# Token stage of a two-layer transformer kernel: input loads one batch further ahead, buffer fills and value halves reordered

## The diff under test

Four edits, all around the first token stage. The load of rows and context for batch n+3 is issued in batch n, between the stores of K and Q; before, the load for batch n+2 was issued at the top of batch n. The four fills of the key head buffers leave the start of the stage and go, one per batch, beside the fills of the query head buffers in batches 0 to 3. GpSimd makes the halves of the late values of batch n at the end of its batch n and no longer in batch n+1 after the context's low half. The stage no longer ends with a wait for the stores of the late keys and values: their semaphores outlive the stage, and VectorE waits for them in the attention, after its first two groups of maxima.

```diff
-    CONSTS = 7 + SLOTS
+    CONSTS = 7
             sp.dma_start(scr["mask"], row[:]).then_inc(m_out, 16)
+            load(2)
             for n in range(B):
-                if n + 2 < B:
-                    load(n + 2)
                 for k, ready in ((KK, kl_ready), (QQ, ql_ready)):
                     sp.wait_ge(ready, DC * (n + 1))
                     sp.dma_start(scr["qk"][n, k]..., pk[n % 2][:, k]).then_inc(qk_out[n % 2], 16)
+                    if k == KK and n + 3 < B:
+                        load(n + 3)
...
-                    sp.wait_ge(set_done, CONSTS + hb + 1)
+                    sp.wait_ge(set_done, CONSTS + 2 * (hb + 1))
...
             for p in range(2):
                 sp.wait_ge(qk_out[p], 32 * (B // 2))
-                sp.wait_ge(lk_out[p], 16 * (B // 2))
-                sp.wait_ge(lv_out[p], 16 * (B // 2))
...
-            for s in range(SLOTS):
-                pool.memset(heads.k[s][:], NSC).then_inc(set_done, 1)
             for n in range(B):
...
                 if n + 2 < B:
                     inverse(n + 2)
+                late_values(n)
                 if n < SLOTS:
+                    pool.memset(heads.k[n][:], NSC).then_inc(set_done, 1)
                     pool.memset(heads.q[n][:], MC).then_inc(set_done, 1)
-                if n > 0:
-                    late_values(n - 1)
-            late_values(B - 1)
... phase_attention, VectorE
             for G in range(LA):
                 for p in range(NPAIR):
                     top(G, p)
+            for out in late_out:
+                dve.wait_ge(out, 16 * (B // 2))
```

More of the change, by code:

```diff
@@ L196, with phase_first @@
 FIRST_LOADS = 3
-def phase_first(nc, c, w, scr, vall, heads, pk, w16, late):
+def phase_first(nc, c, w, scr, vall, heads, pk, w16, late, lk_out, lv_out):
     wraw, wl16 = late.take([P, DC, 2, D]), late.take([P, 2, DC, 2, D], F16)
@@ L218, in phase_first @@
     const_in, w_in, m_in, m_out = c.sem("const_in"), c.sem("w_in"), c.sem("m_in"), c.sem("m_out")
-    x_in, c_in, qk_out, lk_out, lv_out = ([c.sem(f"{n}{p}") for p in range(2)]
-                                          for n in ("x_in", "c_in", "qk_out", "lk_out", "lv_out"))
+    x_in, c_in, qk_out = ([c.sem(f"{n}{p}") for p in range(2)] for n in ("x_in", "c_in", "qk_out"))
     (wraw_in, wraw_ready, wlh_ready, wll_ready, lbias_in, lbias_ready, lk_ps, lkh_ready, lkl_ready, lv_ps, lvf_ready,
@@ L818, in _, with phase_attention @@
                 project(QQ, psQ, q_ps, ql_ready)
-def phase_attention(nc, c, causal, scr, vall, oall, heads, extra, spare, prep):
+def phase_attention(nc, c, causal, scr, vall, oall, heads, extra, spare, prep, late_out):
     LA = 2
@@ L2493, in build @@
         ew_in = kept.enter_context(nc.semaphore("ew_in"))
+        lk_out, lv_out = ([kept.enter_context(nc.semaphore(f"{n}{p}")) for p in range(2)] for n in ("lk_out", "lv_out"))
         xs_out = [kept.enter_context(nc.semaphore(f"xs_out{p}")) for p in range(4)]
@@ L2511, in build @@
                   {"x_src": a["x"], "c_src": a["ctxT"], "qk": qk0, "mask": mask, "lk": lk, "lv": lv}, vall, heads, pk,
-                  w16, Arena(wall, 6 * EW))
-            phase("a0", phase_attention, False, {"qk": qk0, "mask": mask}, vall, oall, heads, Arena(wall, arena.at), spare, prep)
+                  w16, Arena(wall, 6 * EW), lk_out, lv_out)
+            phase("a0", phase_attention, False, {"qk": qk0, "mask": mask}, vall, oall, heads, Arena(wall, arena.at), spare, prep,
+                  lk_out + lv_out)
             phase("t1", phase_second,
@@ L2518, in build @@
             phase("a1", phase_attention, True, {"qk": qk1, "mask": None, "ew": ew, "ew_to": ew_to, "ew_in": ew_in},
-                  vall, oall, heads, Arena(wall, arena.at), None, None)
+                  vall, oall, heads, Arena(wall, arena.at), None, None, ())
             y_tile = walled.enter_context(nc.sbuf_tensor("rows", [P, 4 * TT * D * 2], F16))
```

## The program it belongs to

```python
kh = ctx @ Wk.T + bk;  vh = ctx @ Wv.T + bv;  qh = layernorm(x) @ Wq.T + bq   # layer 1, 16 heads
x = x + softmax(mask(qh @ kh.T / 4)) @ vh @ Wo.T + bo
x = x + causal_self_attention(layernorm(x));  x = x + mixture_of_experts(layernorm(x))
K2 = ctx @ Wk2 + bk2;  V2 = ctx @ Wv2 + bv2                                   # layer 3, one head
x = x + (softmax(layernorm(x) @ Wq2 @ K2.T) / 16) @ V2;  x = x + gated_ffn(x)
```

## Where the time went without the edit

| | before |
|---|---|
| median of 3 runs | 1998.21 us (1998.17 to 1999.44) |
| profiled execution, its own time / its span | 1994.08 us / 1992.3 us |
| PE, DVE, ACT, POOL busy over the span | 87%, 64%, 54%, 30% |
| PE busy, 40 to 60 us | 20.00 of 20 us |
| PE busy, 60 to 120 us | 45.95 of 60 us |
| PE busy, 140 to 160 us | 12.51 of 20 us |
| DMA, 40 to 160 us | about 180 GB/s |

### Its profile

One profiled execution on the slowest core, in us unless ns is written; L12 is line 12 of the kernel. 1 busy time (PEld: TensorE's weight loads), 2 busy tenths in 40 slices (PEclk: granted clock), 3 DMA queues, 4 the chain that ended last, 5 costly groups with the idle time before them and its releaser, 6 DMA issues. The chain is left out here.

```text
span 1992.3 us, 40145 instructions
## 1 busy us (share of the span) xinstructions
PE 1726.0 (87%) x13889; PEld 1062.1 (53%) x13890; DVE 1278.9 (64%) x2266; ACT 1083.9 (54%) x2089; POOL 587.8 (30%) x492
## 2 busy tenths in 40 slices
PE   6885988899989799999778399999999837999997
PEld 4551222222267444444467288888888714665555
DVE  5556888899656577777358545555555446676763
ACT  4442877788835267777544144444444324555652
POOL 5433399880043023333247600000000042232000
PEclk9996999999999889999877599999999968999999
DMA  5552366651034312211433311111111151222100
GB/s 176 192 172 100 116 205 204 202 168 52 1 109 125 93 39 78 60 50 33 158 123 116 132 39 48 48 48 47 43 48 48 53 174 53 85 78 83 41 12 22
DMA packets 105412, 182.99 MB, mean 92 GB/s; under 512 B 16424, under 2 KB 78016, under 8 KB 101440
## 3 DMA queue, kind: packets, MB, share of 16 engines
q1 hardware_dynamic: 98560, 163.41, 25.0%
q0 software_dynamic: 6144, 16.79, 2.6%
q10 hardware_dynamic: 576, 1.05, 0.1%
HBM read 107.01 MB, written 69.74 MB: 89 GB/s over the span
## 5 line engine op out<-in xcount | busy, mean ns | idle before, releaser
L1178 DVE TENSOR_REDUCE a_nm<-a_psS 128x2 f32<-128x1024 f32 (+1 forms) x384 | 434.0, 1175 | 63.2 <-PE a_psS L1028 52.3
L1158 ACT ACTIVATE a_prob<-a_psE 128x512 f32<-128x512 f32 (+2 forms) x660 | 337.1, 562 | 101.6 <-PE a_psE L1050 97.5
L1050 PE MATMUL a_psE<-wall 50*128 50x512 f16 (+3 forms) x1024 | 282.0, 349 | 31.4 <-DMA wall<-a_nrow 19.0
L1028 PE MATMUL a_psS<-wall 49*128 49x512 f16 (+4 forms) x1024 | 264.5, 361 | 38.6 <-PEq L2484 18.0
L1788 ACT ACTIVATE rows<-ex_psH,ex_b 128x256 f32<-128x256 f32 x312 | 130.8, 470 | 215.2 <-PE ex_psH L1819 215.2
L1819 PE MATMUL ex_psH<-ex_xT,wall 128*128 128x256 f16 x1872 | 231.5, 274 | 7.0 <-issue 3.6
L1833 PE MATMUL ex_psY<-wall,ex_hl 128*128 x1872 | 229.8, 273 | 1.5 <-DVEq L1735 0.4
L1050 PEld LDWEIGHTS a_psE<-wall 50*128 50x128 f16 x1024 | 75.0, 95 | 261.6 <-ACT a_prob L1158 109.3
L1819 PEld LDWEIGHTS ex_psH<-ex_xT,wall 128*128 x1872 | 182.3, 98 | 33.5 <-issue 12.1
L1833 PEld LDWEIGHTS ex_psY<-wall,ex_hl 128*128 128x128 f16 x1872 | 179.3, 98 | 32.1 <-issue 11.0
L1746 DVE CAST ex_hl<-rows 128x512 f16<-128x512 f32 x156 | 66.7, 427 | 181.0 <-ACT rows L1788 179.2
(11 more groups left out here) (278 smaller groups left out, 3058.3 us busy)
## 6 DMA issues: line engine op xcount, KB each, us to landing
s_qk<-wall SPq DMA_DIRECT2D x32, 512.0 KB, 3.1
wall<-s_qk SPq DMA_DIRECT2D x128, 128.0 KB
xall<-in_w SPq DMA_DIRECT2D x16, 1024.0 KB, 12.0
s_ew<-xall SPq DMA_DIRECT2D x16, 1024.0 KB, 9.2
wall<-s_ew SPq DMA_DIRECT2D x14, 1024.0 KB, 10.2
rows<-s_xs SPq DMA_DIRECT2D x39, 256.0 KB, 2.6
s_ys<-ex_yo SPq DMA_DIRECT2D x39, 256.0 KB, 2.2
t_xin<-in_x SPq DMA_DIRECT2D x16, 512.0 KB, 4.7
```

The source lines that it names most:

```text
L1028: last = pe.matmul(psS[:, bank, col:col + n], Q6[s][at:at + SROWS, pr, t * P:(t + 1) * P], K6[s][at:at + SROWS, pr, 0:n], start=True, stop ...
L1050: last = pe.matmul(psE[unit % NE][:, col:col + w], K6[s][at:at + EROWS, pr, t * P:(t + 1) * P], Q6[s][at:at + EROWS, pr, S - w:S], start=T ...
L1158: act.activation(prob_of(unit)[:, 0:w], psE[unit % NE][:, 0:w], ACT.Exp, scale=ESC).then_inc(p_ready, 1)
L1178: dve.tensor_reduce(nm[G % NM_BUF][:, t, :, i], psS[:, at:at + 2, 0:n], axis=AX.X, op=ALU.max, negate=True).then_inc(s_free, 1)
```

## On the chip

Faster: a run takes 1.5% less time than it did.

| | before | after |
|---|---|---|
| median | 1998.19 us (1997.58 to 1999.44, 4 runs) | 1969.51 us (1962.52 to 1969.85, 4 runs) |
| profiled execution, its own time / its span | 1994.08 / 1992.3 us | 1969.85 / 1967.8 us |
| last matmul block of the token stage starts | 149.73 us | 122.37 us |
| first matmul of the attention | 164.91 us | 130.54 us |

The kernel is 28.7 us faster by the medians; the ratio after to before is 0.985, with a 95% interval of 0.9834 to 0.9866.

The account below looks back on a forecast made before the run. The prediction took TensorE to set the pace, lengthened by a few gaps others force on it. Its terms, 4.95 + 13.2 + 4 x 2.5 + 3 = 31 us saved, gave 1967 us, from 1958 to 1980.

Parts of the forecast that it names:

- Rows came late because of their place in SyncE's order: Token-stage batches: VectorE waited 29.6 us for rows, costing TensorE 13.2 us in three gaps; loads ahead of head loads land in time.
- The strongest rival: Token stage: the single queue makes rows late, gaps stay, key fills add 7 us, about 2005 us; chance of slower 0.03.
- About a batch earlier: Loads of rows in the token stage: issued about a batch earlier and ahead of that batch's head loads, they should land in time.
- The start: Start of the token stage: moving fills lets GpSimd reach its work about 7 us earlier, closing TensorE's 4.95 us gap.
- The slow blocks: Token stage: each TensorE gap leaves a block at the lower clock, 2.5 us more each, 4 x 2.5 in the sum.
- The end: End of the token stage: dropping the wait for the last stores to land saves an estimated 3 us; barrier and code remain.
- The attention only starts earlier: Behind the token stage: the whole 31 us saving is on TensorE's chain, and the attention only starts earlier.

## Looking back

### Why the prediction was right, and in which terms it was off

**The main cause.** The kernel became 28.7 us faster, 1998.19 to 1969.51 us, because TensorE lost its gaps in and behind the first token stage: the attention's first matmul moved from 164.91 to 130.54 us, 34.4 us earlier. The largest part is the earlier loads of rows and context. Starting from the kernel after, with the loads put back alone that matmul came 16.4 us later, with the four fills put back alone 7.3 us, with the wait at the stage's end put back alone 7.9 us (6.9 us in the gap itself), and with the value halves put back alone 1.4 us. The four add up to 33.0 us of the 34.4 us; each holds up to 1 us of chance from the stage's first key block.

**Rows came late because of their place in SyncE's order: right.** In a late batch of the kernel before, SyncE issues its loads of head buffers for the attention (the head loads), then a store of late values, and only then the rows, which VectorE has wanted since 106.7 us (116.67 less 9.95):

```profile
103.47 3.02 SPq L189 DMA_DIRECT2D wall<-s_qk  x4
...
107.18 0.44 SPq L251 DMA_DIRECT2D s_lv<-wall  x1
...
107.66 0.43 SPq L242 DMA_DIRECT2D t_xin<-in_x  x1
...
116.67 1.41 DVE L345 BATCH_NORM_STATS2 t_stats<-t_xin 128x6 f32<-128x256 f32 x4 [9.95 <-DMA t_xin<-in_x]
```

The prediction said that VectorE's waits for rows turn into TensorE's gaps before the value blocks, and that an earlier load ends them. The earlier loads alone, in the kernel before, moved the attention by 19.7 us; the term was 13.2 us of gaps and three slow blocks of 2.5 us, 20.7 us. Of the 29.6 us of VectorE's waits for rows that the prediction cited, 4.75 us were for the first rows of all, which this edit doesn't touch. The strongest rival, that the queue itself is too slow, fell: with the change the same transfers ran at 249 GB/s in a stretch where they had run at about 180, and no rows were late.

**"About a batch earlier" was loose.** With the loads put back, rows were issued about 1 us before VectorE wanted them and landed 9.0 us after issue. In the change they are issued 12.6 us before use, but 5.6 us left no gap either when the load still stood ahead of the head loads. So a lead of a few microseconds was enough ahead of the head loads and a value store; what a longer lead behind them would do was not tested. The median from issue to landing of a load of rows was 6.0 us before and 4.1 us after. The Trainium skill, "DMA: Bandwidth & Descriptors", section "Queues, rings and completion order", says that one engine's DMAs feed the same rings, which each DMA engine consumes in order. The trace agrees: of two stores of 512 KB each in the kernel after, the late keys, issued ahead of the head loads, landed in 3.6 us and the late values, issued right behind them in six of the eight batches, in 7.5 us (medians).

**The start: right.** The fills of 7.08 us held up GpSimd, GpSimd the norm's power, VectorE waited for it and TensorE for a bank: 4.95 us and a slow block. Putting the fills back alone brought the gap back (4.78 us) and moved the attention by 7.3 us, of which 0.7 us came from the stage's first key block; the term was 7.5 us.

**The slow blocks: counted once too often.** The prediction gave every gap a slow block, four in all. In the trace before, the gaps of 4.95, 4.34 and 6.34 us were each followed by a slow one (5.28, 5.04 and 5.30 us where 2.75 or 2.78 is normal), but the value block after the gap of 2.57 us took 2.79 us:

```profile
79.12 5.04 PE L147 MATMUL t_psV<-wall,t_ctx 128*128 128x256 f16 x24 [4.34 <-DVE wall L399]
...
97.99 2.79 PE L147 MATMUL t_psV<-wall,t_ctx 128*128 128x256 f16 x24 [2.57 <-DVE wall L399]
...
102.45 2.75 PE L136 MATMUL t_psK<-t_ctx,wall 128*128 128x512 f16 x12 [0.80 <-DVE wall L412]
```

The Trainium skill, "TensorE: Matmul & The Clock Gate", section "Part 1: The HAM clock gate (the "warmup" mystery)", says that an idle TensorE goes to half its clock and busy work brings it back; the trace agrees with the factor of two: the granted clock was 0.50 to 0.54 in the three slow blocks and 1.00 in the one of 2.79 us. In the sum this error stayed small, as a gap of 0.80 us before a key block had been left out: the stage's last block moved by 27.4 us, where gaps and slow blocks had been put at 28.2 us.

**The end: the mis-sized term.** The prediction counted 3 us for the wait for the last stores. The gap fell from 12.40 to 5.39 us, 7.0 us, and putting the wait back alone brought 12.26 us. The 3 us were not worked out from a row, while the trace before has the two waits of SyncE at the stage's end, 5.7 and 1.2 us, both for stores of late values:

```profile
SPq L287 <- DMA s_lv<-wall: 5.7, 1, 5.7
...
SPq L288 <- DMA s_lv<-wall: 1.2, 1, 1.2
```

Together they are 6.9 us, and the kernel after has no such wait. The store's own median from issue to landing was 7.4 us in the kernel before, against 3.0 us of a late-key store; that the last value stores stand right behind head loads fits this, but was not tested by itself.

**"The attention only starts earlier": not borne out to the microsecond.** 34.4 us at the attention's start became 28.7 us in the medians. In the two profiles the rest of the kernel, from that matmul to the span's end, took 1827.4 us before and 1837.3 us after. In all, TensorE was busy 1726.0 us before and 1731.6 us after, with the same 13889 matmuls, although the token stage had lost its slow blocks. One stretch, the same 20 us of the attention counted from its first matmul, is an example of such a difference; first before, then after:

```profile
284.87:304.87 20.00, 15.95 (x120) 4.19 (x120) 15.98 (x16) 15.36 (x32) 18.74 (x5) 1.00 0.62 195
```

```profile
250.50:270.50 20.00, 17.24 (x110) 4.09 (x108) 14.86 (x15) 13.71 (x28) 17.38 (x5) 0.83 0.56 173
```

The granted clock was 1.00 in one and 0.83 in the other, and TensorE was busier with fewer matmuls. Whether this is a cost of the change stays open. The 10 us do not arise in one place: counted from the attention's first matmul, an early matmul of the second attention (the first into `a_psS` with 64 rows) comes 1.7 us later than in the kernel before, the experts' first matmul into `ex_psH` 5.0 us and the end 9.9 us, and none of the edits touches the stages behind the first attention. Over eight profiles (the two kernels and six variants) one edit fits the order: the three kernels with the key fills at the start took 1827.4 to 1831.1 us from the attention's first matmul to the end, the five with the fills moved 1837.3 to 1841.5 us. Up to that matmul of the second attention the two groups still overlap (513.6 to 520.3 and 516.9 to 522.4 us). Against a cost of the moved fills speaks that the kernel after with only the fills put back had a median of 1977.76 us, 8.2 us above the kernel after, where its attention had started 7.3 us later; its profile, of 1970.64 us, was one of the faster of its seven runs, which lay between 1965.27 and 1983.17 us. The last 6 us are also within the spread of the kernel before, which ran from 1987.74 to 2006.82 us, and were not tested further.

So the sum, 31 us for a measured 28.7, is the right mechanism with two errors of opposite sign at the end: 4 us too little for the stage's end, and about 6 us that did not reach the total. That the forecast of 1967 us came within 3 us of the measured time is in part luck.

### What to carry to other kernels

Read a late load at its issue: compare the time of issue with the time of the first wait for it, and look at what the same queue was given just before. In this kernel a load that stood 5.6 us before its use, ahead of bulk transfers that nobody waits for yet, did as well as one that stood 12.6 us before it. Fills and other set-up work belong into an engine's waits, not ahead of its first work on the critical path, and a stage should wait at its end only for what the next stage reads: here the wait for two more stores held TensorE for 6.9 us.

### What the runs showed of the hardware that was not expected

The first key block of the stage, 12 matmuls with the same work ahead of it in every kernel, took from 3.43 to 4.74 us over the eight profiles (the two kernels and six variants), against 2.75 us for a later block of the same size. The granted clock reads 1.00 over this block in all eight, so these profiles do not show why. This alone moved everything behind it by up to 1.3 us, as much as the smallest of the four edits is worth.
